# Maximum couples placed anew among the score tiles, and softmax sums spread by f32 products

## The diff under test

Couples of the next pair's maxima are no longer made one ahead of each score tile: steps 3, 7, 11 and 15 have none ahead, and the tiles 4, 8, 12 and 15 have one behind them, ahead of the visit. The sum is spread by f32 products of prob_sum with f32 ones; the halves, the passes of ScalarE and VectorE that make them, and their semaphores are gone. GpSimd's first addition into prob_sum now waits for the spread that reads that buffer.

```diff
+        ones64 = sb("ones64", [128, 64], F32)
...
+        MAX_AHEAD = {0: 0, 1: 1, 2: 2, 4: 3, 5: 5, 6: 6, 8: 7, 9: 9, 10: 10, 12: 11, 13: 13, 14: 14}
+        MAX_BEHIND = {4: 4, 8: 8, 12: 12, 15: 15}
...
                         if kt == 1 and behind == 2:
-                            pool.wait_ge(sum_low, p.times(2, -2))
+                            pool.wait_ge(sum_spread, p.times(1, -1))
...
-                    if step == 4 and behind:
-                        split_sum(q, 1)
...
                 if not last:
-                    split_sum(p, 0)
                     keep_max_rows(n)
...
-            split_sum(end, 0, True)
-            split_sum(end, 1, True)
+            act.wait_ge(summed_late, 2 * ADDS)
+            act.wait_ge(summed, 2 * ADDS * PAIRS)
             keep_sum(end, side, False)
...
-            def spread_sum(q, dst):
-
-                pe.wait_ge(sum_high, q.times(2, 2))
-                pe.wait_ge(sum_low, q.times(2, 2))
+            def spread_sum(q, dst, last=False):
+
+                pe.wait_ge(summed, q.times(2 * ADDS, 2 * ADDS))
+                if last:
+                    pe.wait_ge(summed_late, 2 * ADDS)
                 for c in range(2):
-                    for part in (1, 0):
-                        for h in range(2):
-                            mm = pe.matmul(dst[ROWS[h], c * 512:(c + 1) * 512], ones[:, 0:64],
-                                           sum_split[:, part, c, h, :], start=part == 1, stop=part == 0)
+                    for h in range(2):
+                        mm = pe.matmul(dst[ROWS[h], c * 512:(c + 1) * 512], ones64[:, :], prob_sum[q.parity][:, c, h, :],
+                                       start=True, stop=True)
                 mm.then_inc(sum_spread, 1)
...
                 for step in range(STEPS):
-                    if not last:
-                        max_tiles(n, step)
+                    if step in MAX_AHEAD and not last:
+                        max_tiles(n, MAX_AHEAD[step])
                     score(p, step, absent)
+                    if step in MAX_BEHIND and not last:
+                        max_tiles(n, MAX_BEHIND[step])
...
-            def split_sum(q, c):
-
-                dve.wait_ge(sum_high, q.times(2, c + 1))
-                dve.tensor_tensor(sum_split[:, 1, c, :, :], prob_sum[q.parity][:, c, :, :], sum_split[:, 0, c, :, :],
-                                  ALU.subtract).then_inc(sum_low, 1)
...
                 for m in range(MAXJ):
                     max_tiles(n, m)
-                    if m == 4 and behind:
-                        split_sum(q, 1)
...
                 if behind:
                     norm_o(q, behind == 1)
-                split_sum(p, 0)
...
                         if kt == 1:
-                            dve.wait_ge(sum_low, p.times(2, -2))
+                            dve.wait_ge(sum_spread, p.times(1, -1))
...
-                        if done == 4:
-                            split_sum(q, 1)
```

More of the change, by code:

```diff
@@ L79, in attention_ffn_program @@
         prob_sum = [sb(f"prob_sum{s}", [128, 2, 2, GROUP], F32) for s in range(2)]
-        sum_split = sb("sum_split", [128, 2, 2, 2, GROUP], F16)
         o_raw = [sb(f"o_raw{s}", [128, S], F32) for s in range(2)]
@@ L180, in attention_ffn_program @@
         summed_late = sem("summed_late")
-        sum_high = sem("sum_high")
-        sum_low = sem("sum_low")
         sum_spread = sem("sum_spread")
@@ L219, in attention_ffn_program @@
         VISITS = {4: (0, 1, 2, 3), 8: (4, 5, 6, 7), 12: (8, 9, 10, 11), 15: (12, 13, 14, 15)}
+        MAX_AHEAD = {0: 0, 1: 1, 2: 2, 4: 3, 5: 5, 6: 6, 8: 7, 9: 9, 10: 10, 12: 11, 13: 13, 14: 14}
+        MAX_BEHIND = {4: 4, 8: 8, 12: 12, 15: 15}
+        assert sorted([*MAX_AHEAD.values(), *MAX_BEHIND.values()]) == list(range(MAXJ))
         SPREAD_AT = 8
@@ L444, in _ @@
             pool.memset(ones[:, :], 1.0).then_inc(consts, 1)
+            pool.memset(ones64[:, :], 1.0).then_inc(consts, 1)
             pool.memset(minus_half[:, :], -0.5).then_inc(consts, 1)
@@ L526, in group @@
                     rstd_of(g.step(-1), 2, True)
-            pool.wait_ge(consts, 6)
+            pool.wait_ge(consts, 7)
             over_pairs(pool, pair, lambda p: pair(p, 2, True))
@@ L599, in keep_o @@
                 act.activation(o_raw[q.parity][:, c * GROUP:(c + 1) * GROUP], o_ps, ACT.Copy).then_inc(o_kept, 1)
[L601 to L608, removed]
             def keep_sum(q, src, first):
@@ L874, in _ @@
             pe.wait_ge(padded, 3)
-            pe.wait_ge(consts, 1)
+            pe.wait_ge(consts, 2)
             def pair(p, behind, last):
@@ L954, in group @@
                     pe.wait_ge(y_added, LAST)
-                    spread_sum(end, side)
+                    spread_sum(end, side, True)
                     pe.wait_ge(o_kept, 2 * PAIRS)
@@ L1190, in group @@
             def group(g, has):
[L1192 to L1195, removed]
                 if g.number == 1:
```

## What the kernel has to compute

```python
q, k, v = (split_heads(x @ w) for w in (w_q, w_k, w_v))
attn = softmax(einsum('bnqd,bnkd->bnqk', q, k) * 64 ** -0.5)
o = einsum('bnqk,bnkd->bnqd', attn, v)            # back to 4 x 1024 x 1024
y = ln(o @ w_proj + b_proj + x, 1e-6) * ln_gamma + ln_beta
x = ln(x + y)
h = silu(x @ wg.T) * (x @ wu.T)                   # wg, wu, wd: int32 / 127, hidden 384
out = ln(x + h @ wd.T)
```

## Where the time went without the edit

| | |
|---|---|
| median of 3 runs | 1478.13 us (1473.93 to 1478.75) |
| profiled execution: time, span | 1477.17 us, 1475.4 us |
| TensorE (PE) busy | 1384.5 us, 94% |
| GpSimd (POOL) busy | 1197.6 us, 81% |
| VectorE (DVE) busy | 1082.7 us, 73% |
| ScalarE (ACT) busy | 812.6 us, 55% |
| granted TensorE clock, mean | 0.984 of full |
| 700 to 786 us (about two pairs): PE, POOL, DVE, ACT busy | 84.3, 74.5, 65.6, 50.6 us |
| chain that ended last | PE 67%, DVE 18%, issue 10% |

### Profiler output for the unedited kernel

The page is one execution under the profiler, slowest core; times in us unless marked ns, Lnnn a source line. Parts: engine busy times, 40 slices in busy tenths (PEclk is TensorE's granted clock), DMA queues, the critical chain, the costliest instruction groups (busy, mean ns, idle before and its releaser), DMA issues.

```text
span 1475.4 us, 27411 instructions
## 1 busy us (share of the span) xinstructions
PE 1384.5 (94%) x9481; PEld 578.4 (39%) x9481; DVE 1082.7 (73%) x1575; ACT 812.6 (55%) x911; POOL 1197.6 (81%) x566
## 2 busy tenths in 40 slices
PE   4799999999999999999999999999999999998686
PEld 2233444344434444334444344434444444432454
DVE  5777777777878777777777777777787877775774
ACT  3355655555655555655655565555565555555344
POOL 5388889888888889988888888988888888997463
PEclk8799999999999999999999999999999999999799
DMA  4000000010000000000000000010000000000001
GB/s 140 7 9 23 23 23 23 17 34 22 8 22 22 22 22 22 22 29 22 13 16 22 22 22 22 22 34 17 22 8 22 22 22 22 17 17 18 0 22 36
DMA packets 43215, 34.14 MB, mean 23 GB/s; under 512 B 20784, under 2 KB 38320, under 8 KB 43184
## 3 DMA queue, kind: packets, MB, share of 16 engines
q1 hardware_dynamic: 41376, 31.39, 7.7%
q10 hardware_dynamic: 1808, 2.36, 0.5%
HBM read 22.81 MB, written 2.35 MB: 17 GB/s over the span
## 4 chain that ended last, share of the span: by engine, by line
PE 67%; DVE 18%; issue 10%; POOL 2%; ACT 2%; DMA 1%; DVEq 0%; ACTq 0%; POOLq 0%; SPq 0%
PE ps L819 27%; PE ps L801 17%; PE ps L781 9%; DVE tile_max L1012 8%; PE ps L806 5%; DVE sum_split L1034 4%; PE ps L737 3%; DVE y_tok L1048 2%; PE ps L830 2%; PE ps L838 2%; DVE k_lo L1006 1%; POOL rstd L501 1%; PE ps L944 1%; PE ps L935 1%; ACT x_split L663 1%
## 5 line engine op out<-in xcount | busy, mean ns | idle before, releaser
L480 POOL TENSOR_TENSOR prob_sum<-prob_sum,probs 128x1024 f32<-128x1024 f32 (+1 forms) x384 | 972.9, 2534 | 34.1 <-ACT probs L592 1.4
L1012 DVE TENSOR_REDUCE tile_max<-ps 128x1 f32<-128x512 f32 x1024 | 627.8, 679 | 267.4 <-PE ps L781 265.9
L592 ACT ACTIVATE probs<-ps 128x1024 f32<-128x1024 f32 x512 | 522.8, 1025 | 326.2 <-PE ps L806 319.4
L819 PE MATMUL ps<-probs,v_slot 128*64 128x512 f32 x2048 | 467.6, 597 | 0.0
L480 POOL TENSOR_TENSOR prob_sum<-probs 128x1024 f32<-128x1024 f32 (+1 forms) x64 | 149.4, 2334 | 169.4 <-ACT probs L592 169.4
L819 PEld LDWEIGHTS ps<-probs,v_slot 128*64 128x64 f32 x2048 | 141.7, 137 | 255.0 <-issue 217.3
L781 PE MATMUL ps<-k_hi,q_hi 64*128 64x512 f16 x1024 | 202.6, 392 | 15.5 <-DVE tile_max L1012 13.8
L801 PE MATMUL ps<-q_hi,k_hi 64*128 64x512 f16 x1024 | 195.7, 378 | 17.5 <-DVE y_tok L1048 16.6
L801 PE MATMUL ps<-q_lo,k_hi 64*128 64x512 f16 x1024 | 195.2, 377 | 0.0
L801 PE MATMUL ps<-q_hi,k_lo 64*128 64x512 f16 x1024 | 195.2, 377 | 0.0
L806 PE MATMUL ps<-m_tile,ones 64*128 64x512 f16 x1024 | 195.2, 377 | 0.0
(11 more groups left out here) (92 smaller groups left out, 920.2 us busy)
## 6 DMA issues: line engine op xcount, KB each, us to landing
row_inv<-inv_dram SPq DMA_DIRECT2D x62, 256.0 KB, 3.8
w_slot<-w_split SPq DMA_DIRECT2D x31, 192.0 KB, 2.2
x_tok<-in_L_attn_x_dram SPq DMA_DIRECT2D x4, 512.0 KB, 14.1
x_slot<-x_split SPq DMA_DIRECT2D x4, 512.0 KB, 2.9
wp_slot<-in_L_attn_w_proj_dram SPq DMA_DIRECT2D x32, 64.0 KB, 2.1
out_dram<-x_split SPq DMA_DIRECT2D x8, 256.0 KB, 2.3
m_tile<-max_rows SPq DMA_DIRECT2D x64, 2.0 KB
sum_t<-row_sum SPq DMA_DIRECT2D x62, 4.0 KB, 2.0
```

The lines of the kernel that those rows point to most:

```text
L480: pool.tensor_tensor(tot, a, probs[:, kt, heads, :], ALU.add).then_inc(summed, 1)
L592: act.activation(probs[:, step % KT, :, :], ring_of(f"S{step}").rearrange("p (h n) -> p h n", h=2), ACT.Exp).then_inc(exped, 1)
L819: mm = pe.matmul(o_ps[ROWS[h], :], v_slot[p.parity][:, kt, ROWS[h]], probs[:, kt, h, :], start=kt == 0, stop=kt == KT - 1)
L1012: dve.tensor_reduce(tile_max[:, h * KT + m // 2, m % 2:m % 2 + 1], side_bank[(2 * m + h) % 3], AX_X, ALU.max).then_inc(row_max, 1)
```

## Forecast, written ahead of the run

TensorE was taken as the bound in the steady part. Terms +27 - 25 - 4 - 3 - 2 = -7 us took 1478 to 1471 us; the prediction was 1472 us, range 1460 to 1487 us.

## Measured

New time over old: 1.0061, so slower.

The changed kernel takes 1485.04 us (1484.25 to 1489.55, 6 runs) against 1477.14 us (1473.92 to 1478.75, 6 runs): a ratio of 1.0061, 95% interval 1.0042 to 1.0079. It is slower by about 8 us, where 1472 us was predicted. The profiled execution took 1484.40 us, with a span of 1482.6 us and a mean granted clock of 0.985, as before.

A forecast was written before the change was run, and what follows sets the result against it.

The forecast's parts named there:

- The dearer spread: At each pair's spread, four f32 products replace eight f16 ones: +0.91 us in each of 30 pairs on TensorE's path, +27 us.
- The waits for k_lo and for the addition into y at the opening: Without VectorE's 3.37 us subtraction, k_lo starts about 1 us earlier and nearly all these TensorE waits go: -25 us.
- The spacing: In the runs of score tiles, moved couples trade waits for VectorE against waits for the exponential, taken as equal; -2 us overall.
- a draw in the runs: Shorter waits for VectorE at couples were taken as equal to new waits for the exponential that holds the ring slot.
- the reciprocal's delay: At the couple delayed by the reciprocal, the new placement was to gain 2 us.
- The forecast's own way to the other side: Only half the opening's waits go and each run loses 0.1 us to the exponentials: about 1492 us; slower had chance 0.23.
- The maximum turned in the last visit: With the couples moved, this maximum was to become just in time; no separate cost was given.
- The end: At the kernel's end TensorE waited 4.3 us for the halves; the f32 spread can start without them: -4 us.
- The last pair: VectorE adds one head's probabilities and loses two subtractions ahead of its o_norm: -3 us.

## Afterwards

### Why the prediction was wrong

The kernel was forecast some 6 us faster, at 1472 us in a range of 1460 to 1487, and came out 8 us slower, at 1485 us (ratio 1.0061, 1.0042 to 1.0079). The time lies in the range; the direction was wrong. The words used below: k_hi, k_lo and q_lo are the f16 halves of the next pair's keys and queries; the opening of a pair is TensorE's stretch of projections, from K's to score tile 0; a couple is the two products of the next pair's maxima.

**The main cause of the measured outcome is that the four f32 products of a spread take 1.77 us of TensorE, the bound, where eight f16 products took 0.88, 25.5 us in 30 pairs, and that what the change gives back at the pair's opening is 20.9 us and not more, while the new placement of the couples costs another 7.7 us instead of gaining.** In kernel totals, the sums' part alone (f32 spread, no passes, couples as before) measured 1480.48 us, ratio 1.0031, and the placement alone (halves and passes as before) 1480.15 us, ratio 1.0019, against 1477.14 us; the two add up to most of the 8 us. Each of the two holds something that the whole lacks, which nearly cancels: the placement alone also shortened the openings by 5.7 us, and the sums' part alone has 3.9 us more in the runs of score tiles.

Point by point:

- *The dearer spread (the sums over the partitions, made by products with ones), forecast +27 us, all on the path: right.* It is +25.5 us in 30 pairs and another 0.9 us in each of the last two pairs. With the f32 spread put in alone and both passes kept, the kernel took 1496.65 us, so nothing hid it. The Trainium skill, "FP8 and Floating Point Precision", TensorE Precision Notes, says that a true FP32 product makes four passes through the array. The trace agrees: 0.44 us (1.77 over four) against 0.11 (0.88 over eight) for an f16 product of the same shape.
- *The waits for k_lo and for the addition into y at the opening, forecast -25 us because VectorE's subtraction goes (the pass that makes the low half of the sum), booked with its 3.37 us as work: this step failed in its mechanism, and in size it was 20.9 us.* The waits for k_lo went whole (11 us); of those for y about half stayed, since ScalarE's k_hi and then VectorE's k_lo, q_lo and addition into y, one after the other, still end 0.2 us after V's projection and the couple behind it. And the 3.37 us of the subtraction were not its work. It works for 1.1 us; the rest is waiting for an addition on GpSimd. With GpSimd's additions halved and everything else as before, the opening shrank by 21.2 us, subtraction included. With the f32 spread in and the subtraction kept, 9.9 of the 11 us of k_lo's wait were gone already, because GpSimd's additions now fell half a microsecond earlier against the seam. So the removal of the passes is worth 16 us (1496.65 to 1480.48 us), too little against a spread dearer by 27. The Trainium skill, "SBUF — State Buffer", Who interferes with whom, states that a VectorE instruction with two SBUF inputs contends with a GpSimd instruction that reads SBUF. The trace agrees: o_norm (VectorE's scaling of the output), with two SBUF inputs, took 3.22 us (median) before and 1.23 us at least, and it ended 1.08 us after GpSimd's addition; k_lo, with one input from PSUM, kept to 1.2 us in all kernels.
- *The spacing, forecast -2 us (a draw in the runs, and the reciprocal's delay gained): this is the step that failed in sign, and the larger part of the miss.* The runs grew by 6.5 us and the visits by 1.2. Both of its parts were seen, the wait for VectorE and the wait for the exponential, but taken as equal without being computed. TensorE's waits ahead of couples fell from 34.0 to 10.8 us, and waits ahead of score tiles came up from nothing to 31.1 us. A tile whose step has no couple is asked for 0.22 us sooner, and the slot is not free: the exponential of the tile before last takes 1.02 us. With the exponential halved, the runs of the new placement were 17.6 us shorter than those of the old (525.9 against 543.5), which shows that this wait, and no seam or weight load, is the cost. The forecast's own way to the other side, 1492 us, named both parts: half of the opening's waits staying, and 0.1 us lost in each run to the exponentials. Measured, the profile's 27.8 us of waits at the opening fell to 8.6, and a run lost 0.05 us.
- *The maximum turned in the last visit, forecast just in time: nearly.* The visits grew by 1.2 us, 0.08 us in every other pair.
- *The end, forecast -4 us: right, -3.8 us*, with TensorE's 4.3 us wait for the halves gone. *The last pair, forecast -3 us:* from the last pair but one to the last output projection it is -1.6 us with two dearer spreads in it (+1.8) and one cheaper opening (-0.7), so about -2.7.

With the terms as measured, +25.5 (spread) - 20.9 (opening) + 7.7 (runs and visits) - 1.6 (last two pairs) - 3.8 (end) is +6.9 us, where the spans differ by 7.2. No further term is needed; of the 14 us between forecast and outcome the spacing is 10 and the opening 4.

Part of each kernel's opening is luck of timing: with the placement alone it moved by -6 us, and with the exponentials halved by about -10 us in one kernel and +10 us in another, though none of these edits touches it. That GpSimd's additions set it is shown by halving them. That their moment does is shown at 130 seams of five kernels: from the K projection to V's it takes 5.57 us less the time by which the addition at the seam ends ahead of the K projection, or 4.38 us where that would be less, within 0.02 us. The changed kernel stands at that least (4.38 us) in its 26 seams from the fifth pair on, so there the placement could give nothing back. What shifts the additions against the seam stays open.

### What to carry to other kernels

Trading passes of an engine that is not the bound for dearer products on the bound engine pays only what the bound engine had waited for those passes; measure that by putting in the dearer product with the passes still in place. A pass that is three times as long as its shortest siblings may be waiting and not working, so look at what else reads SBUF at that moment before its length is booked as a gain. Here the 3.37 us held 1.1 us of work. And where two waits alternate at a bound engine, moving work away from one gives time to the other: compute the earliest start by both, and take the later.

### What the runs showed of the hardware

- VectorE's passes with both inputs in SBUF and GpSimd's additions, which read SBUF too, take turns whole instruction by whole instruction. In the kernel before, all 31 passes of o_norm and 62 of the 64 subtractions end 1.08 to 1.10 us after the end of an addition. An addition alone lasts 2.37 us, one that is issued while such a pass is under way lasts 3.21 us, and two such passes in a row each wait for one addition (3.23 and 3.37 us for about 1.1 us of work each).
- VectorE's k_lo, with one input in PSUM and one in SBUF, takes 1.21 to 1.23 us in all eight kernels, with one of GpSimd's additions running beside 30 of its 32 passes in seven of them.
- Shortening ScalarE's exponential from 1.02 to 0.60 us moved the wait ahead of V by 0.34 us in a pair, down in one kernel and up in another. In the first, GpSimd's addition ended 1.20 us ahead of the K projection (mean) instead of 0.75; in the second 0.64 us instead of 1.08.
